# Convolution, attention and experts on one core: VectorE's gate work dealt over rounds 6 to 10, and an activation table loaded ahead of the convolution

## The chip, the cores and the metric

One core of one Trainium2 chip runs the whole program in one launch. The metric is the device time in microseconds, median of the runs. Before the change it was 2197.28 us (three runs, 2189.58 to 2199.57 us).

## What is computed

The input is x, 32 images of 256 channels by 14 by 14 places (6272 tokens). Three layers follow each other; only the parts that matter here are kept:

```
d = irfft(rfft(x over channels) * wfilt);  x = x + gelu(conv1x1(d) + b)
t = tokens(x)
t = t + proj(softmax(LN(q) LN(k)^T / 4) v)          # 16 heads of 16, q k v from LN(t)
xt = LN(t); scores = softmax(xt @ gate_w.T); topk_w, topk_idx = top_k(scores, 2)
t = t + shared_ffn(xt) + sum over e of topk weight * ffn_e(xt)     # 8 experts, 1024 hidden
```

## The kernel before

The program has two stages. `attention` does the convolution, the attention, the gate (logits, two best experts, places in the experts' lists) and the shared network; `experts` then does the routed networks. The change lies in `attention` alone.

**The work of a pair.** The 32 images are taken in 16 pairs (PAIRS) of 392 tokens. A pair passes through `front` (9 steps: Fourier product, filter, convolution with Gelu, mean, variance, q, k, v, and the norms of q and k), then 16 score tiles (`tile`, which only find each row's greatest score), then 16 attention rounds (`rounds`: scores again, Exp, product with v), then `post` (gate), `turns`, `slices` (first layer of the shared network, a burst of 8) and `results` (its second layer).

**The order.** `schedule` writes one order by hand, and every engine walks through it and does its own share. An `iteration` has rounds r = 0 to 15 of one pair's attention. Into each round go pieces of other pairs: `post` of the pair before, `tile` of the pair behind, `front` of the pair after that, and the shared network of the pair two before. Within a round the order is: rounds, turns, post, first tile, half of a front step, the rest of it, the burst (round 4 only), results, second tile. The lists TILES_AT, STAGE_AT, HALF_AT and RESULT_AT say what falls into which round: tile 0 in round 5, tiles 1 and 2 in round 6, tile 3 in round 7, then two in each of rounds 8 to 13. Iterations 4 to 11 run in a hardware loop, two to a turn. In iterations 14 and 15 no `front` is left; in 15 and in the two `drain` calls there are no tiles.

**What waits for what.** Each engine takes its instructions in order. A score tile is computed by TensorE into SC[1] (L1024) and reduced by VectorE to MX (L835, one `tensor_reduce`). There is one such buffer, so TensorE's tile s waits for the reduction of tile s-1:

```
pe.wait_ge(mx_done, STEPS * a + s)
```

VectorE's `post` in round 6 stands in its queue ahead of the reduction of tile 1. It is made of: four `tensor_scalar` that normalise the tokens into XNT (L739), a cast to half precision XRH, shown as XR (L745), the logits LG (L747), their greatest TOPG (L750), the compares A and Q (L753, L754), LE (L756), and A times a table (L760) and A plus Q (L763). `post` in round 8 ranks the experts (RK, L766, to ENTRY, L781).

GpSimd's `post` in round 8 subtracts XRH from XNT into the low half of XR (L512). It stands behind its squaring of the centred tokens for the variance (SQ, shown as G, L491), which `front` step 2 asks for in round 5 and whose variance product TensorE does in round 7 (L928, F<-G,K). ScalarE's logarithm and Exp then give RS, VectorE multiplies XC by it in round 7 (L810), and TensorE starts q with it in round 8 (L928, F<-XC,WQK).

**The Gelu of the convolution.** In round 4 ScalarE's `front` step 1 waits for the convolution, copies the logits out (`take_logits`, ZL, L593) and does two Gelus (L609). TensorE's burst (L1120) waits for the first. All other functions of the stage but the shared network's Gelu use the table set of logarithm and Exp; `close` asks for that set again behind each burst (L687). The table for Gelu is loaded by an automatic load (L609, ACT_TABLE_LOAD), in front of the first Gelu.

Waits count on semaphores: `gstep` counts VectorE's gate steps (31 in a pair), `pstep` GpSimd's.

Of the kernel before, what the change touches and what calls it, by code (L numbers as in the profile page):

```python
# [15 lines left out]
ALU = mybir.AluOpType  # L16
# [4 lines left out]
B, C, HW = 32, 256, 196  # L21
# [8 lines left out]
COMBOS = NT // TT  # L30
# [79 lines left out]
def attention(nc, keep, entry_d, ws_d, rows_t, x, filt, cst, conv_wT, conv_b, wqkT, bqk, qk_sb, wv, bv, wp, bp,  # L110
# [3 lines left out]
    with ctx:  # L114
# [335 lines left out]
        def _(pool):  # L450
# [56 lines left out]
                nc.gpsimd.tensor_tensor(NOUGHT[0:1, 2:3], NOUGHT[0:1, 0:1], NOUGHT[0:1, 1:2], ALU.add).then_inc(gated, 1)  # L507

            def post(r, b, ahead):
                if r == 8:  # L510
                    pool.wait_ge(gstep, GSTEPS * b + 13)
                    nc.gpsimd.tensor_tensor(XRH[:, :, C:2 * C], XNT[:], XRH[:, :, 0:C], ALU.subtract).then_inc(pstep, 1)  # L512
                if r == 12:
                    pool.wait_ge(counts_out, b + 1)
                    pool.wait_ge(gstep, GSTEPS * b + 27)
                    pool.wait_ge(pstep, PSTEPS * b + 1)
                    nc.gpsimd.tensor_tensor(SV[:, 0, :].rearrange("p (i e) -> p i e", e=NE), PFX[0:TT, 0:COMBOS * NE]  # L517
                                            .rearrange("p (i e) -> p i e", e=NE),
                                            keep.CNT[0:TT, :].rearrange("p (o e) -> p o e", o=1)
                                            .to_broadcast([TT, COMBOS, NE]), ALU.add).then_inc(pstep, 1)  # L520
                    pool.wait_ge(pstep, PSTEPS * b + 2)
                    nc.gpsimd.tensor_tensor(keep.CNT[:], keep.CNT[:], PFX[:, COMBOS * NE:], ALU.add).then_inc(pstep, 1)
                    nc.gpsimd.tensor_tensor(Z[:], MK[:].rearrange("p c (o n) -> p c o n", o=1)
                                            .to_broadcast([TT, 2, 2, COMBOS * NE]),
                                            SV[:].rearrange("p (o q) n -> p o q n", o=1)
                                            .to_broadcast([TT, 2, 2, COMBOS * NE]), ALU.mult).then_inc(pstep, 1)
                if r == 0 and not (isinstance(b, int) and b == 0):
                    scatter(b - 1)
# [28 lines left out]
        def _(act):  # L557
# [10 lines left out]
            def post(r, b, ahead):  # L568
                if r == 2:
                    act.wait_ge(turned, b + 1)  # L570
                    if not (isinstance(b, int) and b == 0):
                        act.wait_ge(gstep, GSTEPS * b - GSTEPS + 12)
                        act.wait_ge(trb_done, b)
                    nc.scalar.copy(TR[:].rearrange("p (a i) c -> p a (i c)", a=2), F[0:TT]).then_inc(tr_evac, 1)
                if r == 5:
                    act.wait_ge(gstep, GSTEPS * b + 8)
                    nc.scalar.activation(RSG[:], MV[:, :, 1:2].rearrange("p i o -> p (i o)"), ACT.Ln,
                                         bias=EPS[0:TT, 0:1]).then_inc(astep, 1)
                    act.wait_ge(astep, 3 * b + 1)
                    nc.scalar.activation(RSG[:], RSG[:], ACT.Exp, scale=-0.5).then_inc(astep, 1)  # L580
                if r == 7:
                    act.wait_ge(gstep, GSTEPS * b + 18)
                    nc.scalar.activation(LE[:], LE[:], ACT.Exp).then_inc(astep, 1)
                if r == 4 and not ahead:
                    take_logits(b)
                if r == 11 and not ahead:
                    take_counts(b)

            def take_logits(b):
                act.wait_ge(logits, b + 1)  # L590
                if not (isinstance(b, int) and b == 0):
                    act.wait_ge(gstep, GSTEPS * b - GSTEPS + 14)
                nc.scalar.copy(ZL[:], LP).then_inc(logits_out, 1)  # L593

            def take_counts(b):
# [5 lines left out]
            def front(s, j, u):  # L601
                a = 2 * j + u
                if s == 1:
                    act.wait_ge(conv_done, a + 1)
                    if not (isinstance(a, int) and a < 3):
                        take_logits(a - 3)
                    act.wait_ge(t1_done, a)
                    for m in range(CT):
                        nc.scalar.activation(GE[:, m, :], F[:, m, 0:NT], ACT.Gelu,  # L609
                                             bias=CB[:, m:m + 1]).then_inc(gelu_done, 1)  # L610
# [82 lines left out]
        def _(dve):  # L693
# [27 lines left out]
            def post(r, b, ahead):  # L721
                at = lambda k: GSTEPS * b + k
                tt, ts, red = nc.vector.tensor_tensor, nc.vector.tensor_scalar, nc.vector.tensor_reduce
                if r == 4:
                    dve.wait_ge(tr_evac, b + 1)
                    for i in range(COMBOS):
                        nc.vector.bn_stats(ST[:, i, :], TR[:, i, :]).then_inc(gstep, 1)
                    dve.wait_ge(gstep, at(4))
                    if not (isinstance(b, int) and b == 0):
                        dve.wait_ge(astep, 3 * b)  # L730
                    dve.sem_inc(stats_ready, 1)
                    for i in range(COMBOS):
                        nc.vector.bn_aggr(MV[:, i, :], ST[:, i, :]).then_inc(gstep, 1)
                if r == 6:
                    dve.wait_ge(astep, 3 * b + 2)
                    if not (isinstance(b, int) and b == 0):
                        dve.wait_ge(pstep, PSTEPS * b)
                    for i in range(COMBOS):
                        ts(XNT[:, i, :], TR[:, i, :], MV[:, i, 0:1], RSG[:, i:i + 1], ALU.subtract,  # L739
                           ALU.mult).then_inc(gstep, 1)  # L740
                    dve.wait_ge(gstep, at(12))
                    if not (isinstance(b, int) and b == 0):
                        dve.wait_ge(x_out, 16 * b)
                        dve.wait_ge(xs_turned, 2 * b)
                    nc.vector.tensor_copy(XRH[:, :, 0:C], XNT[:]).then_inc(gstep, 1)  # L745
                    dve.wait_ge(logits_out, b + 1)
                    tt(LG[:], ZL[:].rearrange("p (i e) -> p i e", e=NE), RSG[:].rearrange("p (i o) -> p i o", o=1)  # L747
                       .to_broadcast([TT, COMBOS, NE]), ALU.mult).then_inc(gstep, 1)
                    dve.wait_ge(gstep, at(14))
                    red(TOPG[:], LG[:], AX.X, ALU.max).then_inc(gstep, 1)  # L750
                    mine = LG[:].rearrange("p i (e o) -> p i e o", o=1).to_broadcast([TT, COMBOS, NE, NE])
                    other = LG[:].rearrange("p i (o e) -> p i o e", o=1).to_broadcast([TT, COMBOS, NE, NE])
                    tt(A[:], other, mine, ALU.is_equal).then_inc(gstep, 1)  # L753
                    tt(Q[:], other, mine, ALU.is_gt).then_inc(gstep, 1)  # L754
                    dve.wait_ge(gstep, at(15))
                    tt(LE[:], LG[:], TOPG[:].rearrange("p (i o) -> p i o", o=1).to_broadcast([TT, COMBOS, NE]),  # L756
                       ALU.subtract).then_inc(gstep, 1)
                    dve.wait_ge(gstep, at(17))
                    flat = A[:].rearrange("p i e j -> p i (e j)")
                    tt(flat, flat, keep.TAB[0:TT, T_LOW:T_LOW + NE * NE].rearrange("p (o m) -> p o m", o=1)  # L760
                       .to_broadcast([TT, COMBOS, NE * NE]), ALU.mult).then_inc(gstep, 1)
                    dve.wait_ge(gstep, at(19))
                    tt(A[:], A[:], Q[:], ALU.add).then_inc(gstep, 1)  # L763
                if r == 8:
                    dve.wait_ge(gstep, at(20))
                    red(RK[:].rearrange("p (i e) -> p i e", e=NE), A[:], AX.X, ALU.add).then_inc(gstep, 1)  # L766
                    dve.wait_ge(astep, 3 * b + 3)
                    red(SUM[:], LE[:], AX.X, ALU.add).then_inc(gstep, 1)
                    dve.wait_ge(gstep, at(21))
                    ts(R16[:, 0:COMBOS * NE], RK[:], 2.0, None, ALU.is_lt).then_inc(gstep, 1)  # L770
                    dve.wait_ge(gstep, at(22))
# [3 lines left out]
                    dve.wait_ge(gstep, at(24))  # L775
                    tt(SV[:, 1, :].rearrange("p (i e) -> p i e", e=NE), LE[:], RCP[:].rearrange("p (i o) -> p i o", o=1)
                       .to_broadcast([TT, COMBOS, NE]), ALU.mult).then_inc(gstep, 1)
                    if not (isinstance(b, int) and b == 0):
                        dve.wait_ge(sent, 2 * COMBOS * 16 * b)
                    token = ENTRY[:, :, :, 2:3].rearrange("p c i o -> p c (i o)")  # L780
                    ts(token, token, float(NT), None, ALU.add).then_inc(gstep, 1)  # L781
                if r == 13:
                    dve.wait_ge(pstep, PSTEPS * b + 4)
                    for c in range(2):
# [115 lines left out]
        def _(pe):  # L900
# [85 lines left out]
            def post(r, b, ahead):  # L986
# [19 lines left out]
                if r == 10:  # L1006
                    if ahead:
                        pe.wait_ge(qk_evac, 8 * b + 28)
                    else:
                        pe.wait_ge(logits_out, b + 1)  # L1010
                        pe.wait_ge(hg_done, FT * b)
                    pe.wait_ge(gstep, GSTEPS * b + 23)
# [533 lines left out]
```

## Time and profile before

| | |
|---|---|
| median of the runs | 2197.28 us |
| the profiled execution, its own time | 2194.75 us |
| its span in the profile | 2192.6 us |
| busy: TensorE, VectorE, ScalarE, GpSimd | 83%, 57%, 42%, 39% of the span |
| mean granted TensorE clock | 0.917 of full speed |

A timeline row gives start, length, engine, line, operation, written tile <- read tiles, shape and count; in square brackets stands how long the engine had been idle and what it waited for. A row of the view of windows gives the stretch, its length, busy time and count of each engine, the granted TensorE clock, the DMA share and GB/s. Times are microseconds from the start of the span. One iteration takes some 85 to 92 us; the rows below are those of one of the hardware loop, where nothing else is said.

### The profile page before, as it was taken

The page shows a single profiled execution, that of the slowest core. Times are in us where ns is not written, and L with a number is a line of the kernel's source. Part 1 is how long each engine was busy: PE and PEld are TensorE (multiplying, and loading weights), DVE is VectorE, ACT ScalarE, POOL GpSimd, SP SyncE. Part 2 cuts the span into 40 slices and gives each one's busy share as a digit, 9 for nine tenths or more (in the row PEclk, how much of TensorE's full clock was granted, in tenths as well). Part 3 has the DMA queues.
Part 4 walks back from the last instruction along what each step waited for, and adds up shares of the span by engine and source line. Part 5 has one row for each costly group of instructions (what it writes and reads, how often), then busy time and mean ns, then how long its engine had stood idle before and what let it go on. Part 6 is the DMA issues. An engine that isn't in the chain of part 4 may idle for free. (4 is left out here: it accounts for less than half of the span.)

```text
span 2192.6 us, 44497 instructions
## 1 busy us (share of the span) xinstructions
PE 1812.4 (83%) x14280; PEld 1248.1 (57%) x14280; DVE 1242.0 (57%) x2867; ACT 916.6 (42%) x1526; POOL 859.3 (39%) x955
## 2 busy tenths in 40 slices
PE   4547688787787887888878878788599999999997
PEld 2223345454454553544545545456489999999996
DVE  1245556656555565564755655643366666666665
ACT  1215444444444444444444445453244444444443
POOL 1210131532523415224144153235266555555554
PEclk8769889999998998999999999889799999999999
DMA  3322331331322413223134133210932232222222
GB/s 108 74 38 67 82 90 36 84 81 55 75 60 62 98 40 73 70 68 80 45 75 100 36 66 74 62 45 19 348 55 50 46 50 46 50 48 49 47 50 38
DMA packets 125995, 150.11 MB, mean 68 GB/s; under 512 B 18958, under 2 KB 105026, under 8 KB 125504
## 3 DMA queue, kind: packets, MB, share of 16 engines
q1 hardware_dynamic: 100096, 118.72, 20.9%
q0 software_dynamic: 25792, 29.87, 8.3%
q8 instruction: 79, 1.29, 0.3%
q14 instruction: 28, 0.23, 0.0%
HBM read 90.79 MB, written 58.19 MB: 68 GB/s over the span
## 5 line engine op out<-in xcount | busy, mean ns | idle before, releaser
L661 ACT ACTIVATE PR<-SC 98x784 f32<-98x784 f32 x256 | 211.4, 826 | 459.7 <-PE SC L1024 458.8
L1241 ACT ACTIVATE H<-hp,B1E 128x256 f32<-128x256 f32 x448 | 212.4, 474 | 335.1 <-PE hp L1418 335.0
L835 DVE TENSOR_REDUCE MX<-SC 98x4 f32<-98x784 f32 x256 | 249.2, 974 | 109.3 <-PE SC L1024 108.9
L1418 PE MATMUL hp<-XT,W1H 128*128 128x256 f16 x1792 | 298.2, 274 | 1.3 <-ACT XT L1235 1.3
L1418 PE MATMUL hp<-XT,W1L 128*128 128x256 f16 x896 | 245.0, 273 | 0.0
L1428 PE MATMUL yp<-W2L,HH 128*128 x896 | 244.2, 273 | 0.0
L1428 PE MATMUL yp<-W2H,HH 128*128 x896 | 244.2, 273 | 0.0
L1428 PE MATMUL yp<-W2H,HL 128*128 x896 | 244.2, 273 | 0.0
L1024 PE MATMUL SC<-KS,QS 48*98 48x196 f16 x1024 | 103.9, 285 | 150.0 <-DVE MX L835 146.6
L1303 DVE TENSOR_TENSOR HL<-H,HH 128x256 f16<-128x256 f32 x448 | 191.4, 427 | 15.5
L1376 POOL DMA_INDIRECT out<-Y,DEST x112 | 182.6, 1630 | 30.8 <-issue 16.7
L1418 PEld LDWEIGHTS hp<-XT,W1H 128*128 x1792 | 175.8, 98 | 22.4 <-issue 1.6
L1024 PEld LDWEIGHTS SC<-KS,QS 48*98 48x98 f16 x1024 | 46.1, 129 | 234.5 <-DVE MX L835 203.8
L499 POOL TENSOR_TENSOR LO<-QC,HI 128x784 f16<-128x784 f32 x32 | 58.3, 1822 | 296.3 <-DVE HI L827 296.3
L1120 PE MATMUL F<-XC,S1H 128*128 128x392 f16 x512 | 136.1, 350 | 30.4 <-ACT RQ L609 28.3
L1064 PE MATMUL AV<-PR,V 98*32 98x196 f32 x2048 | 146.8, 360 | 9.0 <-ACT PR L661 9.0
L1133 PE MATMUL AV<-S2H,HHS 128*98 128x256 f16 x512 | 148.6, 290 | 4.3 <-POOL HLS L549 2.9
L517 POOL TENSOR_TENSOR SV<-PFX,CNT 98x32 f32<-98x32 f32 x16 | 4.5, 280 | 366.6 <-ACT PFX L599 366.6
L1133 PE MATMUL AV<-S2L,HHS 128*98 128x256 f16 x512 | 146.4, 286 | 0.0
L1133 PE MATMUL AV<-S2H,HLS 128*98 128x256 f16 x512 | 145.8, 285 | 0.0
L1308 DVE SCALAR_TENSOR_TENSOR Y<-yp,B2E 128x256 f32<-128x256 f32 x112 | 42.4, 420 | 173.5 <-PE yp L1428 173.5
L535 POOL DMA_INDIRECT entry_d<-ENTRY,SLOT x128 | 124.3, 971 | 40.0 <-issue 40.0
(181 smaller groups left out, 3787.4 us busy)
## 6 DMA issues: line engine op xcount, KB each, us to landing
WC<-in_w SPq DMA_DIRECT2D x64, 256.0 KB, 4.1
FL<-in_filt SPq DMA_DIRECT2D x16, 588.0 KB, 7.4
QS<-split_d SPq DMA_DIRECT2D x96, 98.0 KB
KS<-split_d SPq DMA_DIRECT2D x96, 98.0 KB
ws_d<-WCH_H SPq DMA_DIRECT2D x64, 128.0 KB, 1.8
ws_d<-WCH_L SPq DMA_DIRECT2D x64, 128.0 KB, 1.9
X<-in_x SPq DMA_DIRECT2D x16, 392.0 KB, 6.5
split_d<-HI SPq DMA_DIRECT2D x16, 392.0 KB, 3.2
```

The source lines that it names most:

```text
L535: nc.gpsimd.indirect_dma_start(entry_d, bass.IndirectOffsetOnAxis(ap=SLOT[:, k:k + 1], axis=0), ENTRY[:, c, i, 1:3], None).then_inc(sent, 16)
L661: nc.scalar.activation(PR[s % 3].rearrange("p h i n -> p h (i n)"), SC[0][0:TT, :, 0:NT], ACT.Exp, scale=HD ** -0.5).then_inc(ex_done, 1)
L835: nc.vector.tensor_reduce(MX[:, 0:2, 2 * pp:2 * pp + 2, combo], SC[1][0:TT, :, 0:NT].rearrange("p h (i n) -> p h i n", i=2), AX.X, ALU.max ...
L1024: mm = nc.tensor.matmul(slot[0:TT, hh, i * HW:(i + 1) * HW], lhs[r, pair0 + i, at:at + TT], rhs[r, pair0 + i, width:width + HW], start=Tru ...
L1064: mm = nc.tensor.matmul(AV[32 * h:32 * h + 32, 0, quad % 2 * HW:(quad % 2 + 1) * HW], V[u][:, 2 * img + kt, 4 * quad + h, :], PR[p % 3][:, ...
L1120: mm = nc.tensor.matmul(F[:, f % 2, 0:NT], w[:, at], XT[:, x, :], start=(k == 0 and w is S1H and x == k), stop=(k == CT - 1 and w is S1L))
L1133: mm = nc.tensor.matmul(AV[0:TT, 1, t % 2 * C:(t % 2 + 1) * C], h[:, f, t * TT:(t + 1) * TT], w[:, f * C:(f + 1) * C], start=(f == 0 and h ...
L1241: nc.scalar.activation(H[f % 4][:], hp[f % 4][:, 0:SLOTS], ACT.Gelu, bias=bias[:, f:f + 1], scale=1.0 / WSCALE).then_inc(gelu_done, 1)
L1303: nc.vector.tensor_tensor(HL[:, f, :], H[f % 4][:], HH[:, f, :], ALU.subtract).then_inc(hl_done, 1)
L1376: nc.gpsimd.indirect_dma_start(out, bass.IndirectOffsetOnAxis(ap=DEST[:, u, s:s + 1], axis=0), Y[u][:, s, :], None, compute_op=ALU.add).th ...
L1418: mm = nc.tensor.matmul(hp[f % 4][:, 0:SLOTS], w[:, at], XT[:, x, :], start=(k == 0 and w is w1h and x == k), stop=(k == CT - 1 and w is w1l))
L1428: mm = nc.tensor.matmul(yp[s][:, 0:C], h[:, f, s * P:(s + 1) * P], w[:, at], start=(f == 0 and h is HH and w is w2h), stop=(f == FT - 1 an ...
```

## The change

VectorE's gate work keeps its operations, but not its places. Round 6 keeps LG, TOPG, A, Q and LE. Round 7 gets the two operations on A and the first two XNT, round 9 the other two XNT, round 10 the cast XRH; round 8 is as before. GpSimd's low half of XR moves from its round 8 to its round 11. The numbers in the waits on `gstep` are changed to fit, and the places of the score tiles stay. ScalarE asks for the Gelu table ahead of the wait for the convolution.

```diff
             def post(r, b, ahead):            # GpSimd
-                if r == 8:
-                    pool.wait_ge(gstep, GSTEPS * b + 13)
+                if r == 11:
+                    pool.wait_ge(gstep, GSTEPS * b + 28)
                     nc.gpsimd.tensor_tensor(XRH[:, :, C:2 * C], XNT[:], XRH[:, :, 0:C], ALU.subtract).then_inc(pstep, 1)
...
             def front(s, j, u):               # ScalarE
                 a = 2 * j + u
                 if s == 1:
+                    nc.scalar.preload_act_table_set("gelu_and_others")
                     act.wait_ge(conv_done, a + 1)
...
+                def normed(first):            # VectorE, in post
+                    for i in (first, first + 1):
+                        ts(XNT[:, i, :], TR[:, i, :], MV[:, i, 0:1], RSG[:, i:i + 1], ALU.subtract,
+                           ALU.mult).then_inc(gstep, 1)
+
                 if r == 6:
                     dve.wait_ge(astep, 3 * b + 2)
-                    if not (isinstance(b, int) and b == 0):
-                        dve.wait_ge(pstep, PSTEPS * b)
-                    for i in range(COMBOS):
-                        ts(XNT[:, i, :], TR[:, i, :], MV[:, i, 0:1], RSG[:, i:i + 1], ALU.subtract,
-                           ALU.mult).then_inc(gstep, 1)
-                    dve.wait_ge(gstep, at(12))
-                    if not (isinstance(b, int) and b == 0):
-                        dve.wait_ge(x_out, 16 * b)
-                        dve.wait_ge(xs_turned, 2 * b)
-                    nc.vector.tensor_copy(XRH[:, :, 0:C], XNT[:]).then_inc(gstep, 1)
                     dve.wait_ge(logits_out, b + 1)
...
-                    dve.wait_ge(gstep, at(17))
+                if r == 7:
+                    dve.wait_ge(gstep, at(13))
                     flat = A[:].rearrange("p i e j -> p i (e j)")
...
                     tt(A[:], A[:], Q[:], ALU.add).then_inc(gstep, 1)
+                    if not (isinstance(b, int) and b == 0):
+                        dve.wait_ge(pstep, PSTEPS * b)
+                    normed(0)
                 if r == 8:
...
+                if r == 9:
+                    normed(2)
+                if r == 10:
+                    dve.wait_ge(gstep, at(27))
+                    if not (isinstance(b, int) and b == 0):
+                        dve.wait_ge(x_out, 16 * b)
+                        dve.wait_ge(xs_turned, 2 * b)
+                    nc.vector.tensor_copy(XRH[:, :, 0:C], XNT[:]).then_inc(gstep, 1)
```

## Rows read from the trace of the kernel before

**Rows 1.** Timeline of TensorE: the first and last of 13 waits, and iteration 14's.

```profile
256.07 0.56 PE L1024 MATMUL SC<-KS,QS 48*98 48x196 f16 x4 [7.08 <-DVE MX L835]
...
1305.91 0.56 PE L1024 MATMUL SC<-KS,QS 48*98 48x196 f16 x4 [6.02 <-DVE MX L835]
...
1382.68 0.56 PE L1024 MATMUL SC<-KS,QS 48*98 48x196 f16 x4 [3.44 <-DVE MX L835]
```

**Rows 2.** Timeline of VectorE, rounds 6 to 10 of one iteration.

```profile
771.77 2.55 DVE L739 TENSOR_SCALAR XNT<-TR,MV,RSG 98x256 f32<-98x256 f32 x4
774.36 0.69 DVE L745 CAST XR<-XNT 98x1024 f16<-98x1024 f32 x1
774.97 0.18 DVE L747 TENSOR_TENSOR LG<-ZL,RSG 98x32 f32<-98x32 f32 x1
...
775.29 2.24 DVE L753 TENSOR_TENSOR A<-LG 98x256 f32<-98x256 f32 x1
777.45 0.41 DVE L754 TENSOR_TENSOR Q<-LG 98x256 f32<-98x256 f32 x1
...
777.90 0.42 DVE L760 TENSOR_TENSOR A<-A,TAB 98x256 f32<-98x256 f32 x1
...
778.70 0.97 DVE L835 TENSOR_REDUCE MX<-SC 98x4 f32<-98x784 f32 x1
780.33 0.98 DVE L835 TENSOR_REDUCE MX<-SC 98x4 f32<-98x784 f32 x1 [0.66 <-PE SC L1024]
...
782.30 0.97 DVE L835 TENSOR_REDUCE MX<-SC 98x4 f32<-98x784 f32 x1
786.05 0.98 DVE L810 TENSOR_TENSOR XC<-XC,RS 128x784 f32<-128x784 f32 x1 [2.79 <-ACT RS L616]
...
789.81 0.98 DVE L835 TENSOR_REDUCE MX<-SC 98x4 f32<-98x784 f32 x1
...
797.61 0.97 DVE L835 TENSOR_REDUCE MX<-SC 98x4 f32<-98x784 f32 x1
```

**Rows 3.** Timeline of TensorE, rounds 4 to 10 of the same iteration.

```profile
759.93 0.51 PE L1120 MATMUL F<-XC,S1H 128*128 128x392 f16 x2 [2.42 <-ACT RQ L609]
...
779.72 0.56 PE L1024 MATMUL SC<-KS,QS 48*98 48x196 f16 x4 [6.26 <-DVE MX L835]
...
781.85 2.98 PE L928 MATMUL F<-G,K 128*128 128x392 f32 x4
...
786.81 0.37 PE L1024 MATMUL SC<-QS,KS 49*98 49x196 f16 x4
...
787.88 1.58 PE L928 MATMUL F<-XC,WQK 128*128 128x392 f32 x4
...
790.84 0.37 PE L1024 MATMUL SC<-KS,QS 48*98 48x196 f16 x4
...
798.96 0.37 PE L1024 MATMUL SC<-KS,QS 48*98 48x196 f16 x4
```

**Rows 4.** Windows: the wait for Gelu in round 4, and within the wait of round 6.

```profile
757.50:760.00 2.50, 0.08 (x2) 0.07 (x2) 1.45 (x8) 2.18 (x4) 0.00 (x0) 1.00 1.05 263
...
775.00:776.00 1.00, 0.00 (x0) 0.00 (x0) 0.96 (x4) 0.00 (x0) 0.87 (x1) 0.99 0.00 0
```

**Rows 5.** Timeline of GpSimd, rounds 5 to 8 of the same iteration.

```profile
771.93 1.60 POOL L491 TENSOR_TENSOR G<-XC 128x784 f32<-128x784 f32 x1 [1.02 <-DVE XC L806]
775.13 2.12 POOL L512 TENSOR_TENSOR XR<-XNT,XR 98x1024 f16<-98x1024 f32 x1 [1.60 <-DVE XR L745]
```

**Rows 6.** Timeline of VectorE, round 6 of iteration 14, without GpSimd beside it.

```profile
1375.90 1.38 DVE L739 TENSOR_SCALAR XNT<-TR,MV,RSG 98x256 f32<-98x256 f32 x4 [1.13 <-ACT RSG L580]
```

**Rows 7.** Timeline of ScalarE, round 4: shortest of 13 waits, then the iteration above.

```profile
239.61 0.19 ACT L593 COPY ZL<-F 98x32 f32<-98x32 f32 x1 [1.15 <-PE F L928]
...
757.79 0.19 ACT L593 COPY ZL<-F 98x32 f32<-98x32 f32 x1 [1.40 <-DVE ST L727]
757.99 1.28 ACT L609 ACT_TABLE_LOAD   x1
```

More of the change, by code:

```diff
@@ L514, in post @@
                     pool.wait_ge(counts_out, b + 1)
-                    pool.wait_ge(gstep, GSTEPS * b + 27)
+                    pool.wait_ge(gstep, GSTEPS * b + 25)
                     pool.wait_ge(pstep, PSTEPS * b + 1)
@@ L571, in post @@
                     if not (isinstance(b, int) and b == 0):
-                        act.wait_ge(gstep, GSTEPS * b - GSTEPS + 12)
+                        act.wait_ge(gstep, GSTEPS * b - GSTEPS + 27)
                         act.wait_ge(trb_done, b)
@@ L581, in post @@
                 if r == 7:
-                    act.wait_ge(gstep, GSTEPS * b + 18)
+                    act.wait_ge(gstep, GSTEPS * b + 13)
                     nc.scalar.activation(LE[:], LE[:], ACT.Exp).then_inc(astep, 1)
@@ L591, in take_logits @@
                 if not (isinstance(b, int) and b == 0):
-                    act.wait_ge(gstep, GSTEPS * b - GSTEPS + 14)
+                    act.wait_ge(gstep, GSTEPS * b - GSTEPS + 9)
                 nc.scalar.copy(ZL[:], LP).then_inc(logits_out, 1)
@@ L748, in post @@
                        .to_broadcast([TT, COMBOS, NE]), ALU.mult).then_inc(gstep, 1)
-                    dve.wait_ge(gstep, at(14))
+                    dve.wait_ge(gstep, at(9))
                     red(TOPG[:], LG[:], AX.X, ALU.max).then_inc(gstep, 1)
@@ L754, in post @@
                     tt(Q[:], other, mine, ALU.is_gt).then_inc(gstep, 1)
-                    dve.wait_ge(gstep, at(15))
+                    dve.wait_ge(gstep, at(10))
                     tt(LE[:], LG[:], TOPG[:].rearrange("p (i o) -> p i o", o=1).to_broadcast([TT, COMBOS, NE]),
                        ALU.subtract).then_inc(gstep, 1)
-                    dve.wait_ge(gstep, at(17))
+                if r == 7:
+                    dve.wait_ge(gstep, at(13))
                     flat = A[:].rearrange("p i e j -> p i (e j)")
@@ L761, in post @@
                        .to_broadcast([TT, COMBOS, NE * NE]), ALU.mult).then_inc(gstep, 1)
-                    dve.wait_ge(gstep, at(19))
+                    dve.wait_ge(gstep, at(14))
                     tt(A[:], A[:], Q[:], ALU.add).then_inc(gstep, 1)
+                    if not (isinstance(b, int) and b == 0):
+                        dve.wait_ge(pstep, PSTEPS * b)
+                    normed(0)
                 if r == 8:
-                    dve.wait_ge(gstep, at(20))
+                    dve.wait_ge(gstep, at(15))
                     red(RK[:].rearrange("p (i e) -> p i e", e=NE), A[:], AX.X, ALU.add).then_inc(gstep, 1)
@@ L768, in post @@
                     red(SUM[:], LE[:], AX.X, ALU.add).then_inc(gstep, 1)
-                    dve.wait_ge(gstep, at(21))
+                    dve.wait_ge(gstep, at(18))
                     ts(R16[:, 0:COMBOS * NE], RK[:], 2.0, None, ALU.is_lt).then_inc(gstep, 1)
-                    dve.wait_ge(gstep, at(22))
+                    dve.wait_ge(gstep, at(19))
                     nc.vector.reciprocal(RCP[:], SUM[:]).then_inc(gstep, 1)
@@ L774, in post @@
                         ts(MK[:, c, :], RK[:], float(c), None, ALU.is_equal).then_inc(gstep, 1)
-                    dve.wait_ge(gstep, at(24))
+                    dve.wait_ge(gstep, at(21))
                     tt(SV[:, 1, :].rearrange("p (i e) -> p i e", e=NE), LE[:], RCP[:].rearrange("p (i o) -> p i o", o=1)
@@ L1011, in post @@
                         pe.wait_ge(hg_done, FT * b)
-                    pe.wait_ge(gstep, GSTEPS * b + 23)
+                    pe.wait_ge(gstep, GSTEPS * b + 20)
                     n = COMBOS * NE
```

## The prediction

> **What bounds the kernel now.** The page's busy shares and 40 slices come first: in the attention stage TensorE is busy most of the time, but with holes and a granted clock below full, while in the experts stage it is nearly solid; the chain that ended last runs through the experts alone and says nothing of this change. So I read TensorE's timeline in the attention stage next, for its longest waits. The longest returns once in each iteration, in round 6, where tile 2 waits for VectorE's reduction of tile 1: 13 times from iteration 1 to 13, with 7.08 us the first and 6.02 us the last, and once more, shorter, in iteration 14 [rows 1]. In the iteration that I work with it is 6.26 us, so TensorE fell idle at 779.72 - 6.26 = 773.46 [rows 3]. VectorE's timeline shows why: its gate work runs without a gap from 771.77 to 778.70, and only then comes the reduction of tile 1 [rows 2]. Last the windows: the clock is full until the very end of the stretch 775 to 776, some 2.5 us into the wait [rows 4], and behind the wait four products take 2.98 us where four of the same shape take 1.58 us a little later [rows 3], so TensorE runs at 1.2 instead of 2.4 GHz there. The stall costs twice: the wait, and a slow stretch behind it.
>
> **Round 6.** The 6.93 us are: XNT 2.59, XRH 0.61, LG to LE 2.93 (774.97 to 777.90), the two operations on A 0.80 [rows 2]. Only the 2.93 stay. They will not stay as long, though. A took 2.24 us and Q, of the same shape and inputs, 0.41. A began 0.16 us after GpSimd's subtraction XR began (775.13) and Q could begin 0.20 us after that ended (777.25) [rows 2, 5]: A was held by it. After the change that subtraction is not there yet, but GpSimd's squaring is, from 771.93 to 773.53 [rows 5]. LG begins at 771.77, A would begin 0.32 later, inside the squaring, and be held until its end. Then Q at 773.73, and 0.45 later (777.45 to 777.90) the reduction of tile 1, at 774.18 instead of 778.70: 4.52 us earlier. If A is held by nothing, it is 771.77 + 0.32 + 0.34 + 0.45 = 772.88, 5.82 earlier; if A's 2.24 is its own length, 771.77 + 2.93 = 774.70, 4.00 earlier. I take 4.52, since both the start and the end of A lie against GpSimd's row. TensorE's tile 2 followed by 1.02 us, so it comes at 775.20, and TensorE waits 1.74 us instead of 6.26.
>
> The Trainium skill, page "SBUF — State Buffer", section "Who interferes with whom", says that a VectorE instruction with two SBUF inputs and a GpSimd instruction that reads SBUF share a read port, that the one that starts second is blocked for the whole of the other, and that `tensor_reduce` is never blocked. By that rule the sum is mine; without it, it is that of the third rival. The same rule speaks against the change in one place: it lets GpSimd's moved subtraction hold VectorE in round 11 (below).
>
> **The slow stretch.** From tile 2 to the first product of q TensorE took 787.88 - 779.72 = 8.16 us at the low clock [rows 3]. At the full clock: tile 2's scores and reduction 1.44 (0.42 until VectorE starts, 0.98, and the hand-over), tile 3's scores 0.30, the variance product with 12 products of `results` 2.96 (787.88 to 790.84, the same mix), then scores, values and tile 4's scores 1.07 (786.81 to 787.88): 5.77 us [rows 2, 3]. In round 4 TensorE waited 2.42 us and the clock stayed at 1.00 [rows 3, 4]; the new wait is shorter, so I take the full clock. q would start at 780.97.
>
> **Round 7** now gets the operations on A, 0.80, and two XNT: 0.69, half of the 1.38 that four take with GpSimd idle [rows 6]. Tile 2's reduction starts at 775.20 + 0.42 = 775.62; tile 3's came 1.97 later (780.33 to 782.30) and now comes 1.97 + 1.49 later, at 779.08. What hides this was VectorE's wait of 2.79 us ahead of XC times RS [rows 2]; with the faster TensorE that cover is used up. The reduction ends at 780.05, the multiplication 0.98 later, at 781.03, so q starts at about 781.05, 0.08 late: 787.88 - 781.05 = 6.83 us gained by then.
>
> **Rounds 8 to 11.** Round 8 keeps its work: tile 4's reduction stays 1.93 behind the start of q (787.88 to 789.81), ends at 783.96, and TensorE wants tile 5 at 781.05 + 2.96 = 784.01: no loss. Round 9's two XNT (0.69) stand ahead of tile 6, whose result TensorE asks for only behind some 3 us of products: nothing. Round 10's cast takes 0.61 (774.36 to 774.97) ahead of tile 8. There the reduction started at 797.61, and TensorE took tile 9 at 798.96 [rows 2, 3]; the new reduction ends at 797.61 + 0.61 + 0.97 = 799.19, tile 9 goes at 799.23: 0.27 lost, between 0 and 0.61. The new waits there (`x_out`, `xs_turned`, with tiles 8 and on queued behind) are for the pair before, as in round 6 today. GpSimd's subtraction then runs from about 798.3 to 800.4; VectorE has two reductions in that time, and its next operation with two inputs starts at about 800.6, so I cost it at nothing; if it is late, up to 0.3 a round. GpSimd's next duty, SV, waits for the counts of round 11; SP's store of XR is in round 12; ScalarE's next TR and TensorE's `turns` come in the next iteration. None is late.
>
> Per iteration 6.83 - 0.27 = 6.56 us; 13 times 85.3. Iteration 14 has no `front` beside it: I count its visible wait, 3.4 us.
>
> **The table.** Today ScalarE waits 1.40 us for the convolution, copies ZL, loads the table in 1.28 us, and then does the Gelu for which TensorE waits 2.42 us [rows 3, 7]. Loaded during the wait, the 1.28 us go wholly where the wait is that long. The shortest of the 13 waits is 1.15 us [rows 7], so the gain is between 15.0 and 16.7 us; I take 16. For the first three pairs no ZL stands between, and nothing changes.
>
> **Sum.** 85.3 + 3.4 + 16 = 104.7 us. The profiled execution took 2194.75 us, a span of 2192.6 and 2.15 around it: 2194.75 - 104.7 = 2090.0. The median of the runs lies 2.5 higher, so 2092.5 us. If A is held by nothing, q starts at about 779.75, and the time is some 17 us less: 2076.
>
> **Rivals.** (1) The clock still falls in round 6. For it: 1.74 us of waiting is followed at once by 0.4 more for tile 3. Against: it stayed full over 2.42 us [rows 4]. Then only 4.52 - 0.27 = 4.25 us are gained a round: 55.3 + 3.4 + 16 = 74.7, 2122.5 us. Chance 0.16. (2) The automatic table load stays beside the one by hand, or ZL's copy asks for the old table again; against it stands that `close` asks by hand too, and that no second load stands ahead of the Exps behind it. Without the 16 us: 2108.5. Chance 0.06. (3) A's 2.24 us are its own, and the 2.59 us of four XNT too. Tile 1 at 774.70, tile 3 at 780.2, q at 782.17: 5.71 - 0.27 a round, 70.7 + 3.4 + 16 = 90.1, 2107 us. Chance 0.08. (4) Slower: the low clock moves instead of going. The dealt work makes short waits in rounds 7 to 10, and TensorE stays at 1.2 GHz from q to tile 9, 787.88 to 798.96, now run at the full clock. That is up to 11.1 us more a round against 4.25 + 1.24 gained: 5.6 lost, 13 times 73, less 3.4: about 2267 us. It decides from 5.5 us of slow products a round on. Against it: the rows of rounds 8 to 10 show no new wait above 0.3 us. Chance 0.02. (5) TensorE's wait is filled again by something that was late beside VectorE (the squaring, ScalarE's Exp) and the table doesn't help: 2197 us, chance 0.03.
>
> **Chances and range.** The forecast has 0.65, with its own range 2078 to 2104. The range that takes in rivals 1 to 3 is 2078 to 2125. A measurement of this kernel can tell about 0.5%, 11 us, from no change. Faster 0.95, same 0.03, slower 0.02.
>
> **What would show it.** In the profile after: tile 2 of round 6 waits about 1.7 us (2.3 by rival 3); A lies against the squaring's end and takes about 1.7 us; the clock stays at 1.00 from round 6 to 8, or falls as in rival 1; q starts some 9.2 us after LG (16.1 today); tile 9 of round 10 waits about 0.3 us; one table load lies within ScalarE's wait and TensorE's wait ahead of the burst is near 1.1 us; an iteration is shorter by 7.8 us. A wait of more than 1 us in rounds 7 to 11 that is not there today, or a low clock in rounds 8 to 10, would make the prediction wrong.

## The result and the profile after

The changed kernel takes 2075.9 us in the median of four runs (2073.19 to 2086.48), the kernel before 2197.33 (2189.58 to 2199.57): a ratio of 0.9462 with a 95% interval from 0.9422 to 0.9502, or 121 us less. A second comparison, later, gave 0.9499 (0.9471 to 0.9526), 109 us less. The forecast of 2092.5 us is a ratio of 0.9523. The first median lies 2 us below the forecast's own range of 2078 to 2104 us; its ratio, applied to the 2197.28 us that the forecast started from, gives 2079 us, just inside, and the second ratio gives 2087 us.

Three lines of the page of the changed kernel's profile: the span with its instructions, the engines' busy time, and the granted clock in 40 slices.

```profile
span 2073.7 us, 44502 instructions
...
PE 1775.2 (86%) x14280; PEld 1228.0 (59%) x14280; DVE 1209.8 (58%) x2867; ACT 913.5 (44%) x1526; POOL 858.9 (41%) x955
...
PEclk8768999999999999999999998887999999999999
```

The span is 118.9 us shorter; the mean granted clock rose from 0.917 to 0.942. Next, timelines of one iteration of the hardware loop, the one whose logits are copied at 700.66. VectorE, rounds 6 to 10:

```profile
713.23 0.18 DVE L743 TENSOR_TENSOR LG<-ZL,RSG 98x32 f32<-98x32 f32 x1
...
713.55 1.61 DVE L749 TENSOR_TENSOR A<-LG 98x256 f32<-98x256 f32 x1
715.09 0.41 DVE L750 TENSOR_TENSOR Q<-LG 98x256 f32<-98x256 f32 x1
...
715.52 0.96 DVE L843 TENSOR_REDUCE MX<-SC 98x4 f32<-98x784 f32 x1
716.95 0.97 DVE L843 TENSOR_REDUCE MX<-SC 98x4 f32<-98x784 f32 x1 [0.47 <-PE SC L1032]
...
719.71 0.73 DVE L737 TENSOR_SCALAR XNT<-TR,MV,RSG 98x256 f32<-98x256 f32 x2
720.36 0.97 DVE L843 TENSOR_REDUCE MX<-SC 98x4 f32<-98x784 f32 x1
721.89 0.97 DVE L818 TENSOR_TENSOR XC<-XC,RS 128x784 f32<-128x784 f32 x1 [0.57 <-ACT RS L617]
...
733.58 0.69 DVE L789 CAST XR<-XNT 98x1024 f16<-98x1024 f32 x1
734.18 0.97 DVE L843 TENSOR_REDUCE MX<-SC 98x4 f32<-98x784 f32 x1
```

GpSimd in the same rounds, its squaring and the moved subtraction:

```profile
713.39 1.49 POOL L491 TENSOR_TENSOR G<-XC 128x784 f32<-128x784 f32 x1 [1.02 <-DVE XC L814]
734.35 2.13 POOL L512 TENSOR_TENSOR XR<-XNT,XR 98x1024 f16<-98x1024 f32 x1 [19.46 <-DVE XR L789]
```

TensorE, rounds 4 to 8:

```profile
701.39 0.51 PE L1128 MATMUL F<-XC,S1H 128*128 128x392 f16 x2 [0.92 <-ACT RQ L610]
...
716.54 0.37 PE L1032 MATMUL SC<-KS,QS 48*98 48x196 f16 x4 [1.62 <-DVE MX L843]
...
717.98 0.37 PE L1032 MATMUL SC<-KS,QS 48*98 48x196 f16 x4 [0.43 <-DVE MX L843]
718.28 2.39 PE L936 MATMUL F<-G,K 128*128 128x392 f32 x4
...
723.86 1.58 PE L936 MATMUL F<-XC,WQK 128*128 128x392 f32 x4
```

ScalarE, round 4:

```profile
699.36 1.28 ACT L604 ACT_TABLE_LOAD   x1
700.66 0.18 ACT L593 COPY ZL<-F 98x32 f32<-98x32 f32 x1
700.74 1.07 ACT L610 ACTIVATE RQ<-F,CB 128x392 f32<-128x392 f32 x2
```

Four things are to be seen. LG is the first gate instruction of round 6, and the reduction of tile 1 starts 2.29 us behind it, where 6.93 us of gate work stood ahead of it [rows 2]. Tile 2 waits 1.62 us instead of 6.26 [rows 3]. A, though, still takes 1.61 us, and lies 0.16 us behind the start and 0.28 beyond the end of GpSimd's squaring. And the table is loaded before the logits are copied, with the Gelu 0.08 us behind the start of the copy; TensorE's wait ahead of the burst is 0.92 us instead of 2.42 [rows 3].

The clock needs more than one iteration. In this one it falls just behind tile 2; in the next, whose tile 2 also waited 1.62 us, it does not. Windows of the changed kernel, this iteration and then the next (the granted clock is the third number from the end):

```profile
716.00:718.00 2.00, 1.03 (x18) 0.51 (x18) 1.53 (x3) 0.88 (x2) 0.00 (x0) 1.00 0.00 0
718.00:721.00 3.00, 3.00 (x11) 1.68 (x12) 2.97 (x7) 0.35 (x2) 0.00 (x0) 0.65 0.26 85
721.00:724.00 3.00, 3.00 (x28) 2.17 (x27) 1.46 (x4) 1.63 (x3) 0.00 (x0) 0.78 0.33 89
724.00:736.00 12.00, 10.79 (x97) 6.57 (x97) 9.30 (x21) 5.26 (x11) 1.65 (x1) 1.00 0.13 39
...
799.00:804.00 5.00, 3.01 (x27) 1.74 (x28) 4.50 (x10) 1.11 (x4) 0.00 (x0) 1.00 0.01 3
```

To see where the time went over all rounds, I measured the distance between marks in each iteration and added up the 13 that have both `front` and tiles beside them: start of ZL, of LG, of the first product of q, of the first product of the projection (AV<-ON,WP), of TR, and of the next ZL. All in us, one profiled execution of each kernel:

| kernel | ZL to LG | LG to q | q to proj | proj to TR | TR to ZL | sum | first ZL at |
|---|---|---|---|---|---|---|---|
| before | 223.2 | 166.1 | 433.2 | 207.5 | 93.0 | 1123.0 | 239.6 |
| changed | 156.8 | 130.2 | 435.3 | 203.6 | 89.5 | 1015.5 | 235.4 |
| changed, second profile | 156.2 | 133.3 | 435.2 | 205.9 | 84.8 | 1015.5 | 235.7 |
| dealing alone | 182.1 | 123.4 | 434.8 | 205.2 | 86.4 | 1031.8 | 246.6 |
| dealing alone, second profile | 181.6 | 127.9 | 434.6 | 204.1 | 94.5 | 1042.7 | 241.1 |
| table alone | 199.8 | 159.4 | 431.3 | 205.3 | 88.2 | 1083.9 | 235.9 |
| subtraction alone | 225.4 | 165.9 | 432.3 | 206.2 | 88.0 | 1117.9 | 241.8 |
| subtraction late | 227.6 | 139.2 | 433.1 | 209.6 | 88.0 | 1097.5 | 242.9 |
| two XNT back in round 6 | 156.7 | 143.9 | 435.3 | 206.1 | 88.1 | 1030.1 | 241.2 |
| 12 products in round 6 | 228.4 | 155.0 | 432.2 | 193.7 | 99.2 | 1108.4 | 243.0 |
| 6 products in round 6 | 221.3 | 153.2 | 432.5 | 192.2 | 88.0 | 1087.1 | 238.8 |
| 6 products before the burst | 233.8 | 159.4 | 432.5 | 193.7 | 88.0 | 1107.5 | 246.4 |
| 3 products before the burst | 218.2 | 164.7 | 431.8 | 192.4 | 91.3 | 1098.5 | 236.2 |
| whole gate out of round 6 | 209.0 | 51.5 | 431.0 | 205.3 | 85.0 | 981.9 | 243.3 |

From ZL to q, where the predicted gains of these 13 iterations lie, the change saves 389.3 - 287.0 = 102.3 us (99.8 in the second profile). From q to the projection, where the prediction had put the cast of round 10, it loses 2.1. Iteration 14 takes 64.3 us from its ZL to the next instead of 67.8, a gain of 3.5. The other 15 us of the 118.9 are elsewhere: 4.2 ahead of the first ZL, 7.4 in the two stretches from the projection to the next ZL, and the rest behind.

Two columns go with the granted clock of the one execution. The first ZL comes at 235 to 240 us in the six profiles whose mean granted clock over the first 235 us is 0.79 or 0.80, and at 241 to 247 in the eight with 0.75 or 0.76. And TR to ZL is 6.4 to 6.8 us in every round whose clock held (3.7 in the last), and some 8 or 10 us in every round whose clock fell there. The kernel before and "subtraction alone", which does the same work at the same times (below), differ by 5 us in TR to ZL, with five such falls in the one and three in the other. So a difference of this size in these columns cannot be put down to a change.

### The profile page after: what moved, and what is told of

Its sections match the earlier page's. It is cut to its first block and busy times, and to the rows that moved or that the text cites. A ratio compares the mean times of both kernels' runs of the same rounds, so it can differ in the third digit from the quotient of the medians.

```text
span 2073.7 us, 44502 instructions
## 1 busy us (share of the span) xinstructions
PE 1775.2 (86%) x14280; PEld 1228.0 (59%) x14280; DVE 1209.8 (58%) x2867; ACT 913.5 (44%) x1526; POOL 858.9 (41%) x955
## 5 line engine op out<-in xcount | busy, mean ns | idle before, releaser
L1311 DVE TENSOR_TENSOR HL<-H,HH 128x256 f16<-128x256 f32 x448 | 191.6, 428 | 15.5
L1032 PE MATMUL SC<-KS,QS 48*98 48x196 f16 x1024 | 99.7, 275 | 94.5 <-DVE MX L843 91.1
L512 POOL TENSOR_TENSOR XR<-XNT,XR 98x1024 f16<-98x1024 f32 x16 | 34.0, 2127 | 278.7 <-DVE XR L789 278.7
L1128 PE MATMUL F<-XC,S1H 128*128 128x392 f16 x512 | 132.0, 341 | 13.8 <-ACT RQ L610 11.3
```

The costliest lines, as they stand in the source:

```text
L1032: mm = nc.tensor.matmul(slot[0:TT, hh, i * HW:(i + 1) * HW], lhs[r, pair0 + i, at:at + TT], rhs[r, pair0 + i, width:width + HW], start=Tru ...
L1128: mm = nc.tensor.matmul(F[:, f % 2, 0:NT], w[:, at], XT[:, x, :], start=(k == 0 and w is S1H and x == k), stop=(k == CT - 1 and w is S1L))
L1311: nc.vector.tensor_tensor(HL[:, f, :], H[f % 4][:], HH[:, f, :], ALU.subtract).then_inc(hl_done, 1)
```

## The experiments

**Table alone.** The kernel before with the one line of the early load.

```diff
                 if s == 1:
+                    nc.scalar.preload_act_table_set("gelu_and_others")
                     act.wait_ge(conv_done, a + 1)
```

> Only the table load by hand is added to the kernel before. Theory: TensorE's wait ahead of the burst falls from 2.4 to about 1 us in 13 rounds and nothing else moves: 14 to 19 us less, about 2180 us, with the wait of 6.0 to 7.1 us in round 6 as it was. Rival: the burst was not on the path, or the automatic load stays: no change, 2197 us.

Measured: 2157.89 us, ratio 0.9837 (0.9809 to 0.9866), some 35 us less, twice what was expected. In ordinary rounds ZL to LG shrinks from 17.18 to 15.77, by 1.41 us: the load's 1.28 and the 0.13 for which the copy had no Gelu beside it. That is 18.3 us in 13 rounds. In three rounds it shrinks by 3.1 (18.73 to 15.65), another 5 us: there the clock had fallen behind the wait for the Gelu. Windows of the kernel before, 2 us long, at the burst of one of those three rounds and of the round in [rows 4]:

```profile
321.73:323.73 2.00, 1.77 (x6) 0.86 (x7) 0.00 (x0) 0.56 (x2) 1.30 (x1) 0.57 0.67 270
...
759.79:761.79 2.00, 1.86 (x12) 1.09 (x12) 0.00 (x0) 1.14 (x3) 1.10 (x1) 1.00 1.07 413
```

A wait of 2.27 us went ahead of the first, of 2.42 us ahead of the second. So nearly the same wait did and did not cost the clock. From LG to q another 6.7 us went, and 9 in stretches that the load does not touch. The Trainium skill, page "ScalarE: Activation LUTs", section "What ACT_TABLE_LOAD costs", counts a drain of about 1.38 us with each load; the median alone would seem to bear that out (13 times 2.66 is 34.6, an estimate from that page), but the rounds do not: 1.41 us is all that one of them gains at a full clock.

**Dealing alone.** The changed kernel without that line.

> The changed kernel without the table load by hand. Theory: the two parts add up, so this is 14 to 19 us above the changed kernel, about 2092 us, and the wait in round 6 stays at 1.4 to 1.7 us. Rival: the parts overlap, because a shorter wait ahead of the burst also keeps the clock up in round 6; then it is over 2100 us.

Measured: 2100.87 us, ratio 0.9587 (0.9541 to 0.9632), 92 us less than before. From ZL to q it saves 83.8 us. LG to q is 9.03 us in nine rounds and 10.4 to 10.6 in four. The time is the rival's (over 2100 us), but its reason is not borne out: behind round 6 the clock fell in fewer rounds without the load, four, than with it, eight.

**Subtraction alone.** The kernel before; GpSimd asks for its subtraction in its round 11 instead of 8, under the same wait.

```diff
-                if r == 8:
+                if r == 11:
                     pool.wait_ge(gstep, GSTEPS * b + 13)
```

> The kernel before with one edit: GpSimd's subtraction into XR stands in its round 11 instead of 8; VectorE's order is as before. Theory that A is held by that subtraction: A takes about 0.41 us instead of 2.24, the wait of round 6 falls by 1.8 us in each of 14 rounds, about 24 us less, 2173 us. Rival, that 2.24 us is A's own length: A and the wait stay as they are, 2197 us.

Measured: 2191.11 us, ratio 1.0008 (0.9987 to 1.0029); A still takes 2.24 us. The experiment says nothing: between its rounds 8 and 11 GpSimd has no other work here, so it began the subtraction 1.60 us behind the squaring, as before. A place in an order moves nothing on an engine that has nothing in between; the wait does.

**Subtraction late.** The same, but waiting for a gate step that VectorE reaches only in round 8.

```diff
-                if r == 8:
-                    pool.wait_ge(gstep, GSTEPS * b + 13)
+                if r == 11:
+                    pool.wait_ge(gstep, GSTEPS * b + 27)
```

> The kernel before with one edit: GpSimd's subtraction into XR waits until VectorE's gate work of round 8 is done. (In the run that only moved its place in the list, GpSimd had nothing to do in between and started it at the same time as before.) Theory that A is held by the subtraction: A takes 0.41 us, the wait of round 6 falls by 1.8 us to about 4.4 us, 13 rounds give 24 us: about 2170 us. Rival, A's own length: nothing moves, 2193 us.

Measured: 2154.06 us, ratio 0.9838 (0.9819 to 0.9857), some 37 us less. Tile 2's wait is 4.2 to 4.6 us in rounds where it was 6.0 to 6.5. A's group in the view by line, of this kernel and then of the changed one (after the bar: busy us, mean ns of one, idle us before them):

```profile
L753 DVE TENSOR_TENSOR A<-LG 98x256 f32<-98x256 f32 x16 | 6.7, 416 | 0.0
```

```profile
L749 DVE TENSOR_TENSOR A<-LG 98x256 f32<-98x256 f32 x16 | 22.2, 1388 | 0.0
```

Nothing of VectorE's was moved, and A falls from 2.24 us to 0.42. GpSimd's subtraction held it. In the changed kernel the squaring holds it instead: the mean of 1388 ns is made of 1.61 us in 13 rounds and 0.41 or 0.42 in the last three, in which no `front`, and so no squaring, runs beside the gate. This is what the Trainium skill, page "SBUF — State Buffer", section "Who interferes with whom", says of two SBUF inputs beside a GpSimd instruction that reads SBUF, and the trace agrees with it here. The profiled execution's span is 29 us shorter (2163.4), of which LG to q has 26.9; it is 10.1 to 11.6 us a round, where 1.82 less would leave 10.7 to 11.5. I had expected 24. This execution is the slowest of the five (2149.53 to 2165.57), so where the rest of the median's 37 us lies its rows do not show.

**Two XNT back in round 6.** The changed kernel; the first two XNT stand behind LE again, ahead of tile 1.

```diff
                 if r == 6:
...
+                    if not (isinstance(b, int) and b == 0):
+                        dve.wait_ge(pstep, PSTEPS * b)
+                    normed(0)
                 if r == 7:
...
-                    if not (isinstance(b, int) and b == 0):
-                        dve.wait_ge(pstep, PSTEPS * b)
-                    normed(0)
```

> The changed kernel with the first two XNT put back into round 6, behind LE. Both theories lengthen the wait of round 6 by 0.7 us, to 2.3 us. Theory that the clock hangs on the length of that wait: the clock falls in more than the six or seven of 13 rounds it falls in now, and stays low longer, so more than 0.7 us a round is lost: 15 to 30 us, about 2095 us. Rival, that the clock is not the point: 13 times 0.7 less the 0.7 saved in round 7, under 10 us, about 2080 us.

Measured: 2094.27 us, ratio 0.9552 (0.9516 to 0.9587), 18 us above the changed kernel's first median and 14 above its second. Tile 2 waits 2.27 us instead of 1.62, and the clock falls in 10 of 13 rounds, where the changed kernel had 8 and, in the second profile, 10. In those LG to q is 11.1 to 12.6 us, in the other three 9.60. The three show what the two XNT cost by themselves, 0.57 us a round more than 9.03, 7.4 us in 13; of the 13.7 us by which LG to q grew (10.6 against the second profile) the rest is the clock, which stayed low longer in two of the rounds (12.6 us). That a longer wait makes the falls more frequent is therefore not shown by this run. The median's further 4 us are not in these stretches.

**12 products in round 6.** The kernel before; TensorE fills its wait of round 6 with f32 products of constants, whose results nothing reads.

```diff
+            def fill(dst, count):
+                for _ in range(count):
+                    nc.tensor.matmul(dst[:, 0, 0:3 * P], K[:, IDENT, :], K[:, 0:3, :].rearrange("p a n -> p (a n)"),
+                                     start=True, stop=True)
+
...
+                if s == 2 and not (isinstance(a, int) and a < 2):
+                    pe.wait_ge(ex_done, STEPS * a - STEPS + 7 + FIRST)
+                    fill(SC[0], 12)
```

> The kernel before, with 12 products of 128x384 that nobody reads put into TensorE's wait of round 6 (4.3 us of 6.3; their result goes into a score buffer that is overwritten next). The wait for VectorE is not made shorter. Theory that the stall costs twice: the clock stays full in rounds 6 to 8 and 2.4 us a round come back, about 31 us, 2162 us. Rival, that only the wait counts: no change, 2193 us, or some us more if the products run late.

Measured: 2182.75 us, ratio 0.9963 (0.9948 to 0.9977). My size was wrong: an f32 product is two matmuls in the trace, so the 12 took 7.9 us instead of 4.3, and tile 2 came 1.4 us late. The clock stayed full from round 6 to q in all rounds with products, so LG to q still fell by 11.1 us; but ZL to LG and TR to ZL grew by 11.4 (the clock fell at the burst in 7 of 12 rounds instead of 3, and between TR and ZL in 7 of 13 instead of 5), and the stretch from the projection to TR shrank by 13.8, of which more below. I first put the whole result down to the clock and the delay, which the next run corrects.

**6 products in round 6.** The same with half of them.

> The kernel before with 6 unread products (12 matmuls of 0.33 us, 3.95 us by the rows of fill_six) in TensorE's wait of 6.3 us in round 6; they fit, so tile 2 is not delayed this time. If the granted clock behind the wait is worth what I think, it stays at 1.00 from round 6 to 8, LG to q falls from 12.5-13.3 to about 10.3 us, and the time falls by 13 x (2.0 to 2.6) = 26 to 34 us, to about 2167 us. If the 2.3 us of idle time left at the end still let the clock fall, LG to q is as before and the time 2197 +- 6. If the clock stays full but time does not fall, the low clock was hidden by something else and my reading of the 20 us that both parts of the change gained beyond their waits is wrong.

Measured: 2167.09 us, ratio 0.9898 (0.9860 to 0.9936), just the expected time, but by luck: it has two causes, of which I had named one. LG to q gives 12.9 us: of the twelve rounds with products it is 10.40 us in the five in which the clock held and 12.1 to 13.2 in the seven others. TensorE's timeline in one of each:

```profile
500.26 0.37 PE L1024 MATMUL SC<-KS,QS 48*98 48x196 f16 x4 [2.58 <-DVE MX L835]
501.71 0.37 PE L1024 MATMUL SC<-KS,QS 48*98 48x196 f16 x4 [0.43 <-DVE MX L835]
502.01 1.58 PE L928 MATMUL F<-G,K 128*128 128x392 f32 x4
505.90 1.58 PE L928 MATMUL F<-XC,WQK 128*128 128x392 f32 x4
...
584.67 0.54 PE L1024 MATMUL SC<-KS,QS 48*98 48x196 f16 x4 [2.41 <-DVE MX L835]
586.77 2.98 PE L928 MATMUL F<-G,K 128*128 128x392 f32 x4
593.00 1.58 PE L928 MATMUL F<-XC,WQK 128*128 128x392 f32 x4
```

From tile 2 to q it is 505.90 - 500.26 = 5.64 us in the one, 593.00 - 584.67 = 8.33 in the other, with the same instructions in between. So the low clock behind round 6 costs 2.7 us in this round, and 1.7 to 2.8 in the seven; the prediction had 8.16 - 5.77 = 2.39. The other 15 us come from the stretch from the projection to TR, at the three turns of the hardware loop (20.4, 20.5 and 20.6 us before, 15.5 to 15.8 now), and lie outside round 6: see the last section.

**6 and 3 products before the burst.** The kernel before; the same `fill` in TensorE's wait for the Gelu.

```diff
                 if f == 0 and not (isinstance(c, int) and c > PAIRS - 5):
+                    pe.wait_ge(mt_evac, c + 3)
+                    fill(SC[1], 6)
```

> The kernel before, with 6 such products put into TensorE's wait ahead of the burst (2.2 us of 2.4); the table load stays where it is. Theory that about half of what the table load by hand gave came from the clock, because the wait of 2.4 us let it fall in some rounds: 8 to 16 us less, about 2182 us, and no fall of the clock in the burst. Rival, that the load itself is worth all of the 35 us: no change, 2193 us.

> The kernel before with 3 unread products (6 matmuls, about 2.0 us) in TensorE's wait of 2.4 us ahead of the burst; they fit, so the burst is not delayed. If the falls of the clock there are part of what the early table load saves, no round dips there, ZL to LG is 17.2 us in all rounds (17.2 and 18.8 before), and the time falls by 4 x 1.6 = 6 us, with a shorter low stretch behind round 6 by up to 16: 2181 to 2191 us. If the table's extra gain has another cause, the time stays at 2197 +- 5.

Measured: 2184.81 us with 6, ratio 0.9957 (0.9937 to 0.9977); these took 4.0 us in a wait of 2.4, and ZL to LG is 18.3 to 18.7 us in the twelve rounds that have them. With 3, 2168.12 us, ratio 0.9883 (0.9857 to 0.9909), below what I expected. ZL to LG is now 17.1 to 17.4 us in all twelve rounds: the falls at the burst are gone, and with them 5.0 us. LG to q gives 1.4 us, not the up to 16 that I had allowed. The loop's turns give 15.1. So the clock at the burst is worth 5 us. Why the early load also shortens LG to q by 6.7 us in the table's own experiment stays open; what its rows show is that the clock was low for some 7 us between the wait of round 6 and q in ten of 13 rounds, where it was low for some 10 us in nine of 13 before.

**The changed kernel and dealing alone, once more**, side by side.

> The changed kernel once more, beside the next one on the same chip, to size the table's term with both of its parts and to see what the start of the program and the seams between iterations do from run to run. If the 13 us that the first comparison shows beyond the steps of the sum are of the chance kind, the first ZL comes anywhere between 235 and 247 us again and the time lies at 2075 to 2095 us; if they belong to the change, it is again 2074 +- 5 and the first ZL near 235.

> The changed kernel without the early table load, once more. By the rows of the rounds (from the copy of the logits to q, 13 rounds) the load is worth 18.5 us beside the dealt work; by the two medians of separate comparisons 25 us. If the rows are right, this kernel lies 15 to 21 us above the one before it in this call, with the rest due to the start and the seams; if the medians are right, 22 to 28 us, and the iterations must show where the other 7 us are.

Measured: 2079.95 us, ratio 0.9499 (0.9471 to 0.9526), and 2103.53 us, ratio 0.9604 (0.9578 to 0.9630). The first ZL of the changed kernel is again near 235 us, which both readings allow; the time, 2080, lies within the first reading's range and 1 us outside the second's, so this does not decide between them. The table's line is worth 23.6 us here, as the medians had said. Its rounds give some 20 from ZL to q (25.4 up to LG, less 5.4 behind it, since the clock falls more often there with the line than without: 18 of 26 rounds against 9 of 26). The falls seem to take turns: without the line, the eight rounds whose clock fell at the burst had no fall behind tile 2, and of the 16 others with a burst, seven had; with it no round fell at the burst, and 16 of 24 fell behind tile 2. Why is not shown. The stretch from TR to ZL holds 9.7 more in this pair and -3.1 in the first, where the clock fell in one execution or the other; that part is not the load's.

**The whole gate out of round 6.** The changed kernel; LG to LE go to round 7 as well, all four XNT to round 9, the cast to round 11, and the numbers in the waits follow.

```diff
-                if r == 6:
+                if r == 7:
                     dve.wait_ge(astep, 3 * b + 2)
...
-                if r == 7:
...
                 if r == 9:
+                    normed(0)
                     normed(2)
-                if r == 10:
+                if r == 11:
```

> The changed kernel with the whole gate work out of round 6: LG to the operations on A in round 7, all four XNT in round 9, the cast in round 11. Theory that what is left of the wait in round 6 is A held by the squaring: the wait falls from 1.6 to about 0.5 us or less, the first product of q comes 1.5 to 2 us earlier, and 13 rounds give 20 to 27 us, about 2052 us. Rival: round 7 is now full, XC times RS comes late by the 1.1 us that moved there, and the gain is under 8 us, or a loss.

Measured: 2050.88 us, ratio 0.9355 (0.9324 to 0.9385): faster than both kernels, by 25 and 29 us against the changed one's two medians, where 20 to 27 were expected. TensorE and VectorE in rounds 6 to 8 of the iteration whose ZL is at 691.58:

```profile
705.77 0.37 PE L1031 MATMUL SC<-KS,QS 48*98 48x196 f16 x4
707.21 0.37 PE L1031 MATMUL SC<-KS,QS 48*98 48x196 f16 x4 [0.44 <-DVE MX L842]
707.51 1.58 PE L935 MATMUL F<-G,K 128*128 128x392 f32 x4
712.06 1.58 PE L935 MATMUL F<-XC,WQK 128*128 128x392 f32 x4 [0.51 <-DVE XC L817]
```

```profile
708.15 0.18 DVE L743 TENSOR_TENSOR LG<-ZL,RSG 98x32 f32<-98x32 f32 x1
708.47 0.42 DVE L749 TENSOR_TENSOR A<-LG 98x256 f32<-98x256 f32 x1
711.04 0.96 DVE L817 TENSOR_TENSOR XC<-XC,RS 128x784 f32<-128x784 f32 x1
```

Tile 2 waits for nothing, A is short because the squaring is over, the variance product runs at the full clock, which held from round 6 to q in all 13 rounds, and what is late next is VectorE's multiplication, for 0.51 us. From ZL to q it is 20.5 us in every round of the loop, against 21.6 or 23.2 in the changed kernel.

## Why the prediction came out as it did

**Round 6** was as described. A held by the squaring: 1.61 us against "about 1.7". Tile 2 waits 1.62 us against 1.74. That it was the subtraction which held A before is shown by the late subtraction; the third rival, A's 2.24 us its own, is out. The second is out as well: the load lies at L604, ahead of ZL, and none at the Gelu's own line (L610).

**The slow stretch** is the step that failed in part: "the new wait is shorter, so I take the full clock". In 5 of 13 rounds it held, and LG to q is 9.03 us, against the predicted 9.28 (771.77 to 781.05). In the other 8 (10 in the second profile) it fell for about 3 us, in the first of them longer, and q came at 10.6. That is the first rival, which had a chance of 0.16 and came in more than half of the rounds, at 1.6 us a round instead of the 2.3 that it was priced at. The reason given was bad: that the clock stayed full over 2.42 us was true of the one iteration that I read, and false at the same place in 3 of the 12 with such a wait (2.27 to 2.34 us). The size of the stretch was right: tile 2 to q takes 5.72 us at the full clock, against 5.77.

**Rounds 7 to 11.** Round 7's cover was used up as said, to the point that VectorE's wait ahead of the multiplication went from 2.79 us to 0.57, in a round with a fall. Tile 9 of round 10, priced at 0.27, waits 0.20 us; from q to the projection the kernel lost 2.1 us in 13 rounds, 0.16 each. The moved subtraction held nothing that shows there. The fourth rival, a low clock in rounds 8 to 10, did not come: 1.00 from 724 to 736, and no fall between q and the projection in twelve of the 13 rounds.

**The table** was undersized: "between 15.0 and 16.7 us; I take 16" against 18.3 for the load alone (1.41 a round, since the Gelu also overlaps the copy now) and 5 to 7 for the falls at the burst, less 5 to 7 for the more frequent falls behind round 6: 18 to 20 beside the dealing.

**The sum** came out closer than its terms, and that is luck. From ZL to q, 6.83 us in each of 13 rounds and 16 for the table make 104.8; measured are 102.3 and 99.8. Up to the projection, with the loss of round 10, it is 101.3 (85.3 and 16) against 100.2 and 97.8. A round whose clock held gained 30.1 - 21.6 = 8.5 us up to q, more than the 8.1 of the forecast, one whose clock fell 6.9. So the eight falls cost some 13 us that the forecast did not have, and they were nearly made up for by the three falls at the burst that went (5 us) and by the half microsecond more in every round (some 6 us).

What made the first comparison 121 us and not 105 lies outside the sum, ahead of the first ZL, from the projection on, and behind iteration 14. As the table of the marks shows, the start and the stretch from TR to ZL go with the clock of the one execution, so that they belong to the change is not shown; the second comparison has 109 us.

## What to carry to other kernels

A queue worked in order should first serve the engine that sets the pace: put what nobody waits for behind the instruction that frees the buffer, and look at what the neighbour engine does in the new place, since a two-input operation of VectorE beside GpSimd was four to five times as long (1.61 and 2.24 us, against 0.42 alone). Read the clock behind a wait in all rounds and not in one. Compare kernels by marks in each iteration before the difference of two medians is put down to a cause: the 6 products met their expected time and owed half of it to another place.

## What the runs showed of the hardware

**The turn of the loop.** In the kernel before, TensorE breaks off in the middle of a group at each of the three turns of the hardware loop, with no wait that the profile shows (`issue`), and runs at the low clock behind it:

```profile
651.78 0.39 PE L1099 MATMUL AV<-IDH,XR 98*128 98x98 f16 x5
654.55 0.41 PE L1099 MATMUL AV<-IDH,XR 98*128 98x98 f16 x3 [2.38 <-issue]
654.77 2.97 PE L928 MATMUL F<-X,K 128*128 128x392 f32 x4
```

The same place with 6 products in round 6, where TensorE's program is longer:

```profile
634.66 0.52 PE L1107 MATMUL AV<-IDH,XR 98*128 98x98 f16 x8
635.02 1.55 PE L928 MATMUL F<-X,K 128*128 128x392 f32 x4
```

All four kernels with added products lack most or all of this gap, 13 to 15 us in the three turns together; all others have it (58 to 64 us in the three stretches, against 47 to 48). The gap alone is 2.0 to 3.0 us; at the changed kernel's third turn the clock held, and the stretch is 17.7 us instead of some 20. In each of these gaps, 30 in ten profiles, the DMA queue of kind `instruction` moves one block of 16 KB, that above at 651.9 for 1.1 us, and TensorE goes on 1.2 to 1.5 us after its end. So TensorE probably waits for the next part of its program there, and with added products the parts fall elsewhere; no run tested this. Without the gap these 13 to 15 us could still be gained.

**The clock's falls are not a function of one wait.** Tile 2's wait of 1.62 us in the changed kernel was followed by a fall in some iterations and by none in others, and so was the wait of 2.2 to 2.6 us with 6 products in round 6 and that of 2.3 to 2.6 ahead of the burst before (a fall in 3 of 12 rounds). Nor can the places be taken one by one: with 12 products in round 6 the clock held there, and fell more often at the burst and ahead of ZL. A forecast for such a wait is a share of rounds, not a yes or no.
